# Causal attention in a fused layer on 8 cores: keys on partitions without a maximum, or queries on partitions with a row maximum and turned rows

### What does this kernel compute?

```python
xn = layernorm(x)                              # x: (8, 2048, 2048)
# attention on xn: 32 query heads, 8 key/value heads, head size 128
q = q * cos + rotate_half(q) * sin
k = k * cos + rotate_half(k) * sin
scores = einsum('bhqd,bhkd->bhqk', q, k) / sqrt(128)
scores = where(causal, scores, finfo.min)
attn = softmax(scores, axis=-1)
s = einsum('bhqk,bhkd->bhqd', attn, v) @ W_out
# feed-forward on xn: 2048 -> 8192 -> 2048
h = layer_norm(gelu(silu(bitlinear158(xn, w1, b1))), ln_g, ln_b)
g = silu(bitlinear158(h, w2, b2))              # weights rounded to -1, 0, 1
return x + s * g
```

### Which lines change?

Stage F now puts queries on partitions. For each of 128 groups (a query tile and one key/value head with its four query heads) the scores of one head with up to 1024 keys form a unit; there are 768 units. TensorE writes the scores and adds the mask of the diagonal tile by a matmul with the identity. VectorE takes the negated row maximum; ScalarE takes the exponential with it as bias and accumulates the sum. One group later VectorE scales the rows in place by the reciprocal sum (from `qt` 8 on, where a row has two units, the two maxima are brought together first), TensorE turns them in 128x128 tiles, VectorE copies the turned units of even number and ScalarE those of odd number to SBUF, and another group later TensorE multiplies them by the values. The sums by a tile of ones, the mask on VectorE and ln/exp of the sums go. The factor of the scores moves into the rotation tables. The ternary step of w1 is made by VectorE alone, in 64 pieces of 2048 columns, one after every second group.

```diff
-    Pp = [sb(p3, f"Pp{j}", [128, 1024], BF16) for j in range(2)]
-    zl = sb(p3, "zl", [128, 1024], F32)
-    zr = sb(p3, "zr", [128, 1024], F32)
-    atile = [sb(p3, f"atile{j}", [128, 1024], BF16) for j in range(2)]
-    tri2 = sb(p3, "tri2", [128, 1024], F32)
-    wch1 = [sb(p3, f"wch1_{j}", [128, 4096], F32) for j in range(2)]
-    tern1 = [sb(p3, f"tern1_{j}", [128, 4096], F8) for j in range(2)]
-    w1lt = [sb(p3, f"w1lt_{j}", [128, 4096], BF16) for j in range(2)]
+    Pp = [sb(p3, f"Pp{j}", [128, 4 * T], BF16) for j in range(2)]
+    PT = [sb(p3, f"PT{j}", [128, 4 * T], BF16) for j in range(2)]
+    atile = [sb(p3, f"atile{j}", [128, 512], BF16) for j in range(2)]
+    nm = [sb(p3, f"nm{j}", [128, 8], F32) for j in range(2)]
+    zs = [sb(p3, f"zs{j}", [128, 8], F32) for j in range(2)]
+    fw = [sb(p3, f"fw{j}", [128, 8], F32) for j in range(2)]
+    fr = sb(p3, "fr", [128, 4], F32)
+    triq = sb(p3, "triq", [128, 128], BF16)
+    wch1 = [sb(p3, f"wch1_{j}", [128, 2048], F32) for j in range(4)]
+    tern1 = [sb(p3, f"tern1_{j}", [128, 2048], F8) for j in range(2)]
     pS = [pst(p3, f"pS{j}", [128, 1024], F32) for j in range(2)]
-    pAV = pst(p3, "pAV", [128, 1024], F32)
-    pZ = pst(p3, "pZ", [128, 1024], F32)
+    pTp = [pst(p3, f"pTp{j}", [128, 1024], BF16) for j in range(2)]
+    pAV = [pst(p3, f"pAV{j}", [128, 512], F32) for j in range(2)]
...
+        def score(i, k):
+            qt, kvh = groups[i]
+            g, c, n = units[i][k]
+            u = first[i] + k
+            if u >= 2:
+                t.wait_ge(S("f_exp"), u - 1)
+            q = qbuf[qt % 2][:, kvh * 512 + g * 128:kvh * 512 + (g + 1) * 128]
+            last = 1024 * c + n == (qt + 1) * 128
+            for c0 in range(0, n, 512):
+                m = min(512, n - c0)
+                diag = last and c0 + m == n
+                k0 = kvh * T + 1024 * c + c0
+                ins = t.matmul(pS[u % 2][:, c0:c0 + m], q,
+                               k_fm[:, k0:k0 + m],
+                               start=True, stop=not diag)
+                if diag:
+                    ins = t.matmul(pS[u % 2][:, n - 128:n], identb[:],
+                                   triq[:], start=False, stop=True)
             ins.then_inc(S("f_s"), 1)
 
-        def attend(a, kt):
-            qt, kvp = blocks[a]
-            g = step0[a] + kt
-            if kt == 0 and a >= 1:
-                t.wait_ge(S("f_at"), a)
-            if kt == 0 and a == 0:
+        def turn(i, k):
+            g, c, n = units[i][k]
+            u = first[i] + k
+            t.wait_ge(S("f_nm"), u + 1)
+            if u >= 2:
+                t.wait_ge(S(f"f_te{u % 2}"), u // 2)
+            for j in range(n // 128):
+                ins = t.transpose(pTp[u % 2][:, j * 128:(j + 1) * 128],
+                                  Pp[i % 2][:, g * T + c * 1024 + j * 128:
+                                            g * T + c * 1024 + (j + 1) * 128],
+                                  identb[:])
+            ins.then_inc(S("f_tr"), 1)
+
+        def attend(i):
+            qt, kvh = groups[i]
+            t.wait_ge(S("f_te0"), even(first[i + 1]))
+            t.wait_ge(S("f_te1"), first[i + 1] // 2)
+            if i >= 2:
+                t.wait_ge(S("f_at"), i - 1)
+            if i == 0:
                 t.wait_ge(S("w1_sc"), 1)
-            t.wait_ge(S("f_exp"), g + 1)
-            for j in range(2):
-                kvh = 2 * kvp + j
-                t.matmul(pAV[:, j * 512:(j + 1) * 512],
-                         v_km[:, (kvh * 16 + kt) * 128:
-                              (kvh * 16 + kt + 1) * 128],
-                         Pp[g % 2][:, j * 512:(j + 1) * 512],
-                         start=(kt == 0), stop=(kt == qt))
-            for j in range(2):
-                ins = t.matmul(pZ[:, j * 512:(j + 1) * 512], ones_bf[:],
-                               Pp[g % 2][:, j * 512:(j + 1) * 512],
+            pt = PT[i % 2][:].rearrange("p (g f) -> p g f", g=4)
+            for kt in range(qt + 1):
+                ins = t.matmul(pAV[i % 2][:].rearrange("p (g f) -> p g f",
+                                                       g=4),
+                               v_km[:, (kvh * 16 + kt) * 128:
+                                    (kvh * 16 + kt + 1) * 128],
+                               pt[:, :, kt * 128:(kt + 1) * 128],
                                start=(kt == 0), stop=(kt == qt))
             ins.then_inc(S("f_av"), 1)
 
-        for a, (qt, kvp) in enumerate(blocks):
-            for kt in range(qt + 1):
-                scores(a, kt)
-                if kt >= 1:
-                    attend(a, kt - 1)
-            attend(a, qt)
+        t.wait_ge(S("const_ld"), 16)
+        for i in range(NG + 2):
+            if i < NG and groups[i][1] == 0:
+                qt = groups[i][0]
+                t.wait_ge(S(f"f_q{qt % 2}"), 16 * (qt // 2 + 1))
+            for k in range(8):
+                if i < NG and k < len(units[i]):
+                    score(i, k)
+                if k == 1 and i >= 2:
+                    attend(i - 2)
+                if 1 <= i <= NG and k < len(units[i - 1]):
+                    turn(i - 1, k)
...
+    def turned_p(e, i, k):
+        g, c, n = units[i][k]
+        u = first[i] + k
+        e.wait_ge(S("f_tr"), u + 1)
+        if i >= 2:
+            e.wait_ge(S("f_av"), i - 1)
+        dst = PT[i % 2][:, g * T + c * 1024:g * T + c * 1024 + n]
+        if u % 2 == 0:
+            e.tensor_copy(dst, pTp[0][:, 0:n]).then_inc(S("f_te0"), 1)
+        else:
+            e.copy(dst, pTp[1][:, 0:n]).then_inc(S("f_te1"), 1)
...
-            v.tensor_tensor(pS[g % 2][:], pS[g % 2][:], tri2[:],
-                            ALU.add).then_inc(S("f_mask"), 1)
-            v.wait_ge(S("f_zr"), a + 1)
-            if a >= 2:
-                v.wait_ge(S(f"f_st{a % 2}"), 16 * (a // 2))
-            v.tensor_tensor(atile[a % 2][:], pAV[:], zr[:],
-                            ALU.mult).then_inc(S("f_at"), 1)
-            if 16 <= a < 48:
-                w1_stt(v, a - 16)
+        def peak(i, k):
+            g, c, n = units[i][k]
+            u = first[i] + k
+            if k == 0 and i >= 2:
+                v.wait_ge(S("f_exp"), first[i - 1])
+            v.wait_ge(S("f_s"), u + 1)
+            v.reduce_max(nm[i % 2][:, 4 * c + g:4 * c + g + 1],
+                         pS[u % 2][:, 0:n], AX.X, negate=True
+                         ).then_inc(S("f_mx"), 1)
+
+        def two(i):
+            return groups[i][0] >= 8
+
+        def spread(i):
+            m, w = nm[i % 2], fw[i % 2]
+            v.drain()
+            v.tensor_tensor(fr[:], m[:, 0:4], m[:, 4:8], ALU.min)
+            v.drain()
+            v.tensor_tensor(w[:, 0:4], fr[:], m[:, 0:4], ALU.subtract)
+            v.tensor_tensor(w[:, 4:8], fr[:], m[:, 4:8], ALU.subtract
+                            ).then_inc(S("f_d"), 1)
+
+        def rates(i):
+            z, w = zs[i % 2], fw[i % 2]
+            v.wait_ge(S("f_exp"), first[i + 1])
+            if not two(i):
+                v.drain()
+                v.reciprocal(w[:, 0:4], z[:, 0:4])
+                v.drain()
+                return
+            v.wait_ge(S("f_w"), i - 63)
+            v.drain()
+            v.tensor_mul(z[:], z[:], w[:])
+            v.drain()
+            v.tensor_add(fr[:], z[:, 0:4], z[:, 4:8])
+            v.drain()
+            v.reciprocal(fr[:], fr[:])
+            v.drain()
+            v.tensor_mul(w[:, 0:4], w[:, 0:4], fr[:])
+            v.tensor_mul(w[:, 4:8], w[:, 4:8], fr[:])
+            v.drain()
+
+        def scale(i, k):
+            g, c, n = units[i][k]
+            P = Pp[i % 2][:, g * T + c * 1024:g * T + c * 1024 + n]
+            v.tensor_scalar_mul(P, P, fw[i % 2][:, 4 * c + g:4 * c + g + 1]
+                                ).then_inc(S("f_nm"), 1)
+
+        for i in range(NG + 1):
+            pend = None
+            for k in range(8):
+                if i < NG and k < len(units[i]):
+                    peak(i, k)
+                if i >= 1 and k < len(units[i - 1]):
+                    if k == 0:
+                        rates(i - 1)
+                    scale(i - 1, k)
+                    if pend is not None:
+                        turned_p(v, i - 1, pend)
+                        pend = None
+                    if (first[i - 1] + k) % 2 == 0:
+                        pend = k
+            if pend is not None:
+                turned_p(v, i - 1, pend)
+            if i < NG and two(i):
+                spread(i)
+            if i % 2 == 1:
+                w1_stt(v, i // 2)
...
-            for kt in range(qt + 1):
-                g = step0[a] + kt
-                if kt == qt:
-                    s.wait_ge(S("f_mask"), a + 1)
-                else:
-                    s.wait_ge(S("f_s"), g + 1)
-                if g >= 2:
-                    s.wait_ge(S("f_av"), g - 1)
-                s.activation(Pp[g % 2][:], pS[g % 2][:], AF.Exp,
```

(167 more changed lines are left out.)

29 lines of the change are left out of this document (2 added, 27 removed).

### Where does the old version spend its time?

The page is one execution under the profiler, slowest core; times in us unless marked ns, Lnnn a source line. Parts: engine busy times, 40 slices in busy tenths (PEclk is TensorE's granted clock), DMA queues, the critical chain, the costliest instruction groups (busy, mean ns, idle before and its releaser), DMA issues.

```text
span 4656.4 us, 47511 instructions; the slowest of 8 cores (4613.7 to 4656.4 us)
## 1 busy us (share of the span) xinstructions
PE 3878.5 (83%) x18116; PEld 2024.6 (43%) x18116; DVE 2184.3 (47%) x1844; ACT 1835.0 (39%) x1845; POOL 656.4 (14%) x411
## 2 busy tenths in 40 slices
PE   4679999655677778877999999849769779999998
PEld 2334444212222223223444444415334357777776
DVE  6637666625655530002665666669959701111111
ACT  5633333244455666662443334327647600000000
POOL 0000111204766510000000000001101100000000
PEclk8889999878889999998999999969979989999999
DMA  7768899514454410008555655577897562222221
GB/s 209 239 167 249 248 259 262 182 54 149 160 182 151 158 52 19 19 14 243 196 185 192 204 194 192 193 214 259 251 244 261 209 244 82 82 82 82 99 86 51
DMA packets 148558, 770.26 MB, mean 165 GB/s; under 512 B 13520, under 2 KB 46448, under 8 KB 92656
## 3 DMA queue, kind: packets, MB, share of 16 engines
q1 hardware_dynamic: 66416, 458.87, 30.5%
q0 software_dynamic: 67376, 252.77, 17.8%
q10 hardware_dynamic: 14544, 55.58, 3.7%
HBM read 607.76 MB, written 201.36 MB: 174 GB/s over the span
## 4 chain that ended last, share of the span: by engine, by line
PE 58%; DMA 13%; DVE 11%; ACT 6%; DVEq 5%; issue 4%; ACTq 1%; another core or an unknown queue 0%; POOL 0%; SPq 0%; POOLq 0%
PE pF L765 19%; PE pM L1198 18%; PE pAV L577 6%; PE pPr L445 5%; PE pZ L583 5%; DMA q_sc<-qstg 4%; PE pS L560 4%; DMA s_sc<-sst 2%; DVE ga L974 2%; DVEq L995 2%; DVE pS L606 2%; DVE gst L989 1%; DVEq L980 1%; ACT Pp L632 1%; ACT zr L639 1%
## 5 line engine op out<-in xcount | busy, mean ns | idle before, releaser
L765 PE MATMUL pF<-w1b,xq1b 128*128 128x512 fp8e4 x4096 | 889.0, 380 | 34.1 <-DMA xq1b<-xq_sc 32.2
L1198 PE MATMUL pM<-w2r,x2q 128*128 128x512 fp8e4 x4096 | 887.9, 380 | 35.3 <-DMA w2r<-w2t_sc 35.3
L1198 PEld LDWEIGHTS pM<-w2r,x2q 128*128 128x128 bf16 x4096 | 698.5, 171 | 224.5 <-issue 39.4
L632 ACT ACTIVATE Pp<-pS 128x1024 bf16<-128x1024 f32 x544 | 550.3, 1022 | 451.9 <-PE pS L560 246.2
L577 PE MATMUL pAV<-Pp,v_km 128*128 128x512 bf16 x1088 | 358.9, 414 | 331.8 <-DVE atile L611 170.8
L765 PEld LDWEIGHTS pF<-w1b,xq1b 128*128 128x128 bf16 x4096 | 401.7, 98 | 521.0 <-issue 40.8
L953 PE MATMUL pO<-wob,at 128*128 128x512 bf16 x2048 | 462.1, 387 | 172.2 <-DMA at<-at_sc 81.6
L445 PE MATMUL pPr<-xn_fm,wpr 128*128 128x512 bf16 x2560 | 563.2, 384 | 44.9 <-DMA wpr<-wkq 24.6
L1216 DVE SCALAR_TENSOR_TENSOR mz<-pM,c2c,b2bc 128x1024 f32<-128x1024 f32 x32 | 39.6, 1280 | 786.9 <-PE pM L1198 786.9
L445 PEld LDWEIGHTS pPr<-xn_fm,wpr 128*128 128x128 bf16 x2560 | 252.4, 99 | 355.6 <-issue 60.6
L674 POOL TENSOR_SCALAR w1lt<-wch,wsc 128x4096 bf16<-128x4096 f32 x32 | 378.2, 11819 | 162.2 <-DMA wch<-w1T 161.6
(11 more groups left out here) (124 smaller groups left out, 3456.3 us busy)
## 6 DMA issues: line engine op xcount, KB each, us to landing
w1p<-w2T SPq DMA_DIRECT2D x64, 1024.0 KB, 6.9
wch<-w1T SPq DMA_DIRECT2D x32, 2048.0 KB, 8.9
wch<-w2T SPq DMA_DIRECT2D x64, 1024.0 KB, 6.2
h_sc<-abuf POOLq DMA_DIRECT2D x32, 2048.0 KB, 11.1
ga<-h_sc SPq DMA_DIRECT2D x32, 2048.0 KB, 10.3
w1p<-w1T SPq DMA_DIRECT2D x38, 1024.0 KB, 6.2
at<-at_sc ACTq DMA_DIRECT2D x37, 1024.0 KB, 7.0
xq_sc<-x2st POOLq DMA_DIRECT2D x32, 1024.0 KB, 10.2
```

The source lines that it names most:

```text
L632: s.activation(Pp[g % 2][:], pS[g % 2][:], AF.Exp, scale=SC_ATT).then_inc(S("f_exp"), 1)
L765: ins = t.matmul(pF[u % 4][:, nb * 512:(nb + 1) * 512], xq1b[:, qt * D + dc * 128: qt * D + (dc + 1) * 128], w1b[bp % 2][:, dc * 1024 + nb ...
L1198: ins = t.matmul(pM[2 * (qt % 2) + db // 2][:, (db % 2) * 512:(db % 2 + 1) * 512], x2_v[:, oc], w2r[:, oc * D + db * 512: oc * D + (db + 1 ...
```

### How long did it take before?

| | before |
|---|---|
| time, median of 3 runs | 4692.99 us (4672.85 to 4820.56) |
| profiled execution, its time | 4657.94 us |
| its span, slowest core | 4656.4 us |
| TensorE (PE) busy | 3878.5 us, 83% |
| TensorE weight loads (PEld) busy | 2024.6 us, 43% |
| VectorE (DVE) busy | 2184.3 us, 47% |
| ScalarE (ACT) busy | 1835.0 us, 39% |
| GpSimd (POOL) busy | 656.4 us, 14% |

### Faster or slower?

Change in run time: +31.2%.

| | before | after |
|---|---|---|
| time, median of all runs on one chip | 4756.77 us (4672.85 to 5112.86, 4 runs) | 6290.81 us (6140.92 to 6469.18, 4 runs) |
| profiled execution, span of the slowest core | 4656.4 us | 6141.7 us |
| attention stage, first scores to last output | 1183 us | 2678 us |

They give a ratio of 1.3116, 95% interval 1.2994 to 1.3238: the changed kernel is slower. The spans differ by 1485 us and the attention stage by 2678 - 1183 = 1495 us, so all of the loss is in the stage that was changed.

A forecast was written before the change was run, and what follows sets the result against it. The prediction took VectorE to bound the attention stage: 1450 us of work plus some 150 us for gaps and waits made 1600 us, +410 us for the stage. With other stages unchanged it forecast 5090 us, range 4970 to 5240.

The forecast's parts named there:

- +410 us in the attention stage: Attention stage, about 1190 us before: forecast to grow by 410 us, with the other stages staying as they were.
- some 150 us for gaps [...] so VectorE bounds the stage: Attention stage: 150 us for gaps between 3,000 instructions and buffer waits, added to VectorE's 1450 us, making VectorE the bound.
- The ring with two score buffers: Score tiles in attention: waits for only two score buffers, counted within the some 150 us for gaps and waits.
- forecast of 1600 us for the stage: Attention stage after the change: VectorE's 1450 us of work plus some 150 us of gaps and waits.
- Maximum 660 us: VectorE's row maximum over 557,000 score columns in 768 pieces, at 1.08 ns a column: about 660 us with overheads.
- Scaling about 200 us, at most 350: VectorE's in-place scaling: 0.56 ns a column for f32 input, put at half on bf16; about 200 us, at most 350.
- Copies 230 us: VectorE's copies of 336,000 turned columns, at 688 ns for 1024: about 230 us.
- (the ternary step) 232 us: VectorE's rounding of w1, in 64 pieces of 1279 + 2351 ns: 232 us.
- The small operations: VectorE's small operations on rates, about 160 ns each, about 2 us in each of 64 groups: 130 us.
- sum of 1450 us: VectorE's work in attention: maximum, scaling, copies, ternary step and small operations together, 1450 us before gaps and waits.
- TensorE "about 1020 us": TensorE's work in attention: about 1020 us, half of it 4352 transposes at 0.12 us, staying below VectorE.
- ScalarE "about 1100 us": ScalarE's work in attention: about 1100 us, with exponentials kept at about 1 us per 1024, staying below VectorE.

### Why was the prediction wrong?

Forecast was 5090 us (4970 to 5240), slower; measured 6290.81 us in the median, 6140.9 us in the fastest run. Direction right, size wrong: +410 us in the attention stage were forecast, +1495 us came. The direction doesn't hang on the failed step: with the order mended the kernel is still 1.12 times as long as before (5171 us).

**The main cause.** A unit is the scores of one head with up to 1024 keys; VectorE takes its row maximum and later scales it, and TensorE then turns it. The changed kernel gives TensorE the scores of unit k+1 only behind the turn of unit k of the group before, and that turn waits for a scaling which VectorE does behind the maximum of unit k. TensorE and VectorE therefore work one after the other: in the attention stage VectorE waits 1157 us for scores and TensorE 1221 us for scaled units. Two units take 7.02 us, in which VectorE's maxima and scalings take 3.1 us and TensorE's scores and turns 3.4 us, never at once. With nothing changed but the scores issued one unit earlier, the attention stage fell from 2678 to 1860 us and the kernel from 6141 to 5323 us, the clock rising from 0.61 to 0.76 along with it; with the matmuls by the values split between the units too, and ScalarE's copy of their result moved to the end of a group, to 1713 us and 5171 us.

**The step that failed: "some 150 us for gaps [...] so VectorE bounds the stage".** The forecast added up VectorE's work, 1450 us, put gaps and waits at 150 us, and took the work of the other engines as overlapped. VectorE was busy 1466 us in the trace, but the stage has 1212 us beyond that in place of the 150, and 1157 us of them are waits for scores. The ring with two score buffers, named as the risk, wasn't it: TensorE waited 7.1 us for a free score tile. With the order mended as above the forecast of 1600 us for the stage is off by 113 us (1713 us), and that of 5090 us by 81 us. The 5090 us are the 410 us on top of about 4680 us; on the median before, 4692.99 us, they make 5103 us.

**VectorE's terms.** Maximum 660 us: 701 us measured. Scaling about 200 us, at most 350: 309 us, 247 ns for a piece of 128 columns and 480 ns for 1024. Halving the cost of a column for bf16 was right, 0.26 ns, but some 210 ns a piece come on top, and 768 pieces make 165 us of it. Copies 230 us: 233. The rounding of the weights w1 to -1, 0, 1 (the ternary step) 232 us: 82 + 151 = 233. The small operations were put at 130 us; their records come to some 95 us. The groups add up to 1571 us, 105 us more than the window's 1466 us, since neighbouring records overlap. So the sum of 1450 us came close in part by luck: the scaling was put 109 us too low, and the overlap, which the forecast didn't know, took 105 us off again.

**TensorE "about 1020 us".** 1328 us measured, at a granted clock of 0.61 of full speed; the same 7232 matmuls took 1121 us at 0.76 and 1069 us at 0.79. TensorE: Matmul & The Clock Gate of the Trainium skill, section What's actually happening, says that the throttled state is the default and that activity releases it. The trace agrees: 0.61 with TensorE waiting for VectorE's scaling in 563 of 768 units, 0.76 with the scores ahead, 0.87 when the waits were filled with idle turns. So the low clock comes from the waits, and it lengthens the round in its turn. With the waits filled and the order as it was the stage went from 2678 to 2552 us only, and VectorE still waited 1010 us for scores. This is a lower bound, since the filling matmuls delay real ones; a round of two units that ran wholly at 2.4 GHz took 5.45 us in place of 7.02 us, which gives an estimate of some 600 us if it held for the whole stage. Even with these taken off, about 2100 us would be left, far above the 1600 us of the forecast.

**ScalarE "about 1100 us".** 1022 us. Its load was no limit, but it closes a second round: its copy of turned rows stands behind the exponential of newer scores. When VectorE scaled before it took the maximum, the kernel took 5881 us, some 260 us less than the changed one, and TensorE then waited 641 us for ScalarE's copies. When the maxima were left out altogether, the stage still took 1837 us with VectorE busy 805 us of it.

**The ternary step.** The forecast added it to VectorE's work; it isn't the cause of the loss: with its first pass given back to GpSimd the kernel was 170 us slower still, 6312.6 us.

**How the 1495 us divide.** They are what the stage grew by, from 1183 to 2678 us. The order between units is 818 us; the block of matmuls by the values, with the copy of its result, 147 us; 530 us are left when both are mended. Of those, 1453 - 1183 = 270 us are VectorE's work beyond the length of the old stage, and 260 us are its remaining gaps: 98 us waits for turned rows, 86 us waits for scores, and the rest short pauses that weren't followed. The clock has no line of its own, as it rose with each mending (0.61, 0.76, 0.79): what it gives back is contained in each part and wasn't separated.

### What carries over to other kernels?

When a step passes through several engines, sum the work of each engine for the floor, and then walk one turn of the steady state through every engine's program order: an instruction that waits holds back all those behind it, also those that need nothing of it. If the walk returns to its start within one unit, the stage takes the sum of the pieces and not the largest. The cure was cheap here: issue the producer of the next unit ahead of the consumer of this one, and cut long blocks of ready work into pieces between them. A fallen clock beside such waits is in part their effect; mend the order first, and the clock rises with it.

### What did the runs show of the hardware?

With the first ternary pass given back to GpSimd, its comparison of 2048 columns took 5.44 us, and a VectorE operation on 8 columns with two inputs in SBUF that met it took 3.87 us in place of 0.17 us. The in-place scaling of bf16 had single cases up to 6283 ns (445 ns in the median). Row maxima, which read PSUM alone, kept their 913 ns mean. SBUF — State Buffer of the Trainium skill, section Who interferes with whom, says that VectorE in its two-port modes, or with two SBUF inputs while GpSimd reads SBUF, contends with GpSimd, and that the later of the two waits for the other's whole instruction. These rows agree in kind: the scalings and the two-input operation lost microseconds, and the maxima nothing. A scaling of 384 columns that began 1.27 us into a pass took 4.28 us and ended 0.13 us after it, as a wait for the whole instruction would have it. The operation of 3.87 us doesn't show this: by the records it began 0.12 us before the pass and ended 1.69 us before the pass did; GpSimd's records are rough.

In the kernel before, the second ternary pass took 8542 ns for 4096 columns in the mean. One that began before a pass of GpSimd took 4.47 us, one that began 3.15 us into such a pass 10.03 us. With the first pass on GpSimd but done by the time, it took 2348 ns for 2048 columns.

The granted clock of one and the same stream of TensorE work moved between 0.61 and 0.79 with its order (and, in the last case, ScalarE's), and the busy time of its matmuls between 1328 and 1069 us: a busy time of TensorE taken from one schedule is no constant of the work.
